# Four-layer attention and mixture-of-experts kernel: layer 0's weight casts, bias additions and down projections are placed elsewhere

**Profile.** How to read it: one execution, slowest core, us unless ns; L and a number is a source line. 1 busy time by engine, 2 the same in 40 slices (tenths; PEclk the granted TensorE clock), 3 DMA queues, 4 the chain that set the end, 5 groups by cost and what they waited for, 6 DMA issues and landing times. The chain is left out here.

```text
span 557.5 us, 12984 instructions
## 1 busy us (share of the span) xinstructions
PE 456.0 (82%) x4941; PEld 301.7 (54%) x4941; DVE 376.1 (67%) x908; ACT 316.1 (57%) x599; POOL 154.5 (28%) x130
## 2 busy tenths in 40 slices
PE   2759868899999998788777876986867978976997
PEld 0326635566766665356544543663634545753796
DVE  4755565987777787796657764757595766779332
ACT  4369954556655556756463458883724457723452
POOL 5519861000000000571033536670324420000000
PEclk9789978999999999899998999997879899999999
DMA  6417800000230000441071602620714100000001
GB/s 214 120 18 203 283 9 1 2 2 1 36 118 1 3 1 1 128 125 30 3 174 20 151 2 57 187 77 1 164 30 121 34 1 2 2 2 1 2 2 39
DMA packets 16774, 32.98 MB, mean 59 GB/s; under 512 B 2805, under 2 KB 5382, under 8 KB 16714
## 3 DMA queue, kind: packets, MB, share of 16 engines
q1 hardware_dynamic: 16714, 32.16, 21.3%
HBM read 29.40 MB, written 0.66 MB: 54 GB/s over the span
## 5 line engine op out<-in xcount | busy, mean ns | idle before, releaser
L671 ACT ACTIVATE work<-work 128x512 f16<-128x512 f32 x100 | 62.4, 624 | 32.5 <-DVE work L1571 31.7
L415 POOL TENSOR_TENSOR rstd<-veps,expo 128x4 f32<-128x4 f32 x16 | 16.6, 1038 | 209.3 <-DVE veps L1305 209.3
L454 POOL TENSOR_TENSOR work<-work 128x512 f16<-128x512 f32 x36 | 44.7, 1242 | 95.9 <-ACT work L671 79.1
L1562 DVE TENSOR_TENSOR work<-bank,work 128x512 f32<-128x512 f32 x64 | 44.1, 689 | 36.2 <-PE bank L768 24.9
L665 ACT ACTIVATE work<-bank 128x512 f32<-128x512 f32 x64 | 38.1, 596 | 51.1 <-PE bank L768 50.9
L766 PE MATMUL bank<-WA,work 128*128 128x128 f16 x288 | 52.3, 220 | 8.1 <-DVE work L1579 8.1
L768 PE MATMUL bank<-WA,work 128*128 128x128 f16 x288 | 52.3, 220 | 0.0
L767 PE MATMUL bank<-WA,work 128*128 128x128 f16 x288 | 52.3, 220 | 0.0
L443 POOL TENSOR_TENSOR WA<-stage,WA 128x768 f16<-128x768 f32 (+1 forms) x27 | 44.8, 1659 | 23.8 <-ACT WA L578 22.3
L766 PE MATMUL bank<-xT,WA 128*128 128x512 f16 x128 | 50.0, 391 | 1.1 <-issue 1.1
L767 PE MATMUL bank<-xT,WA 128*128 128x512 f16 x128 | 49.9, 390 | 0.0
(11 more groups left out here) (225 smaller groups left out, 1193.3 us busy)
## 6 DMA issues: line engine op xcount, KB each, us to landing
stage<-in_ffn_w SPq DMA_DIRECT2D x34, 384.0 KB, 3.6
CB<-comb_scratch SPq DMA_DIRECT2D x16, 384.0 KB, 7.4
CB<-in_fside SPq DMA_DIRECT2D x8, 512.0 KB, 4.8
KM<-KT SPq DMA_DIRECT2D x64, 32.0 KB
CB<-comb_scratch SPq DMA_DIRECT2D x8, 256.0 KB, 4.1
WB<-in_attn_w SPq DMA_DIRECT2D x1, 576.0 KB, 5.3
X<-in_x SPq DMA_DIRECT2D x1, 512.0 KB, 4.3
WB<-in_ctxT SPq DMA_DIRECT2D x1, 512.0 KB, 5.3
```

The source lines that it names most:

```text
L454: pool.tensor_tensor(hl[:, u % 4, :], h32[u % 2], hh[:, u % 4, :], ALU.subtract).then_inc(s["hl_done"], 1)
L671: act.activation(hh[:, v % 4, :], h32[v % 2], ACT.Copy).then_inc(s["hh_done"], 1)
L1562: tt(h32[u % 2], bank[2 + u % 2][:, :], gated[u % 2], ALU.mult).then_inc(s["h32_done"], 1)
```

**Starting point.**

| what | value |
|---|---|
| time, median of 3 runs | 560.6 us (560.05 to 560.9) |
| the profiled execution's own time | 559.2 us |
| its span in the trace | 557.5 us |
| TensorE busy | 456.0 us (82%) |
| VectorE busy | 376.1 us (67%) |
| ScalarE busy | 316.1 us (57%) |
| GpSimd busy | 154.5 us (28%) |
| chain that ended last: largest shares | TensorE 17%, VectorE 14%, ScalarE 9% |

**Task.**

```python
x = x + jnp.tanh(g_xattn[0]) * _L0_xattn_ref(_layernorm(x), ctx, ctx, Wq, bq, Wk, bk, Wv, bv, Wo, bo)
x = x + jnp.tanh(g_ffn[0]) * _L0_ffn_ref(_layernorm(x), ...)
...
# attention ends with: return out @ Wo.T + bo
# layer 1's scores get + spatial_bias + directional_bias
def _swiglu(flat, gate_w, up_w, down_w):          # layer 0: a shared expert and 7 routed ones, width 512
    return jax.nn.silu(flat @ gate_w.T) * (flat @ up_w.T) @ down_w.T
# layers 1 and 2: 16 experts of width 64 and a shared one of width 128
h = jax.nn.silu(xf @ w1[e].T + b1[e]) * (xf @ w3[e].T + b3[e])
y = y + gatew[:, e:e + 1] * (h @ w2[e].T + b2[e])
```

**Modification.** In layer 0 the downs run three units behind the gates (two before). Eight of layer 0's sixteen grains are cast beside its attention, one to a tile; the other eight and layer 1's five are cast at units 8 to 29 and 38 to 50 of layer 0's feed-forward. The first four bias additions of layer 1 run when unit 33, 36, 53 and 56 has its high half, and not at the head of the feed-forward. GpSimd adds the output bias, which VectorE has multiplied with the gate's tanh once at the start. In layers 1 and 2 the product of a routed expert is written to PSUM, over the up projection, and multiplied with its routing weight from there. The cores of the diff:

```diff
-TURN_AT = 2
+TURN_AT = 3
+CAST_AT = list(range(8, 32, 3)) + list(range(38, 53, 3))
+BIAS_AT = (33, 36, 53, 56)
...
-SPLIT_AT = [[range(2 * p, 2 * p + 2) for p in range(TILES)],
-            [range(GRAIN_AT[1] + a, GRAIN_AT[1] + b) for a, b in ((0, 1), (1, 2), (2, 3), (3, 4), (4, 4), (4, 5), (5, 5), (5, 5))],
+SPLIT_AT = [[range(p, p + 1) for p in range(TILES)],
+            [range(0)] * TILES,
...
# GpSimd, in each attention
+                    if p == 1 and l < 3:
+                        pool.wait_ge(s["xn_ready"], 4 * l + 2)
+                        pool.wait_ge(s["bo_scaled"], 1)
+                        pool.tensor_tensor(X[:, :, :], X[:, :, :], bc_mid(BO[:, l, :], TILES), ALU.add
+                                           ).then_inc(s["bo_added"], 1)
+                        pool.wait_ge(s["bo_added"], l + 1)
...
                 if l == 0:
-                    for p in range(4):
-                        add_bias(p)
+                    for n in range(len(CAST_AT)):
+                        low_grain(TILES + n)
+                        for p in range(len(BIAS_AT)):
+                            if n + 1 == sum(c < BIAS_AT[p] for c in CAST_AT):
+                                pool.wait_ge(s["hh_done"], BIAS_AT[p])
+                                add_bias(p)
# ScalarE, in the feed-forward
-                    if l == 0 and u == 0:
+                    if l == 0 and u in CAST_AT:
+                        high_grain(TILES + CAST_AT.index(u))
+                    if l == 0 and u == 1:
                         normalise_tokens(2 * l + 1, 1)
# TensorE, in the feed-forward
-                for u in range(UNITS[l] + 2):
+                for u in range(UNITS[l] + (2 if l else 3)):
...
+                    if l == 0 and u == TURN_AT + 1:
+                        slice_out(u - 3)
                     if 1 <= u < UNITS[l]:
                         slice_in(l, u)
...
-                    if l == 0 and u == 4:
+                    if l == 0 and u == TURN_AT + 2:
                         logits(l)
-                    if u >= 2:
+                    if l and u >= 2:
                         slice_out(u - 2)
+                    if l == 0 and u >= 3 and u != TURN_AT + 1:
+                        slice_out(u - 3)
# VectorE
+                tt(BO[:, 0:3, :], BO[:, 0:3, :], bc_last(TG[:, 0:3], D), ALU.mult).then_inc(s["bo_scaled"], 1)
...
-                        link(stt(X[:, :, :], bc_mid(BO[:, l, :], TILES), TG[:, l:l + 1], X[:, :, :],
-                                 ALU.mult, ALU.add))
...
-                    ins = stt(h32[u % 2], bank[2 + u % 2][:, :], b3, gated[u % 2], ALU.add, ALU.mult)
+                    up = bank[2 + u % 2][:, :]
+                    ins = stt(up if c else h32[u % 2], up, b3, gated[u % 2], ALU.add, ALU.mult)
                     if c:
                         link(ins)
...
-                        ins = tt(h32[u % 2], h32[u % 2], CB[:, j, :], ALU.mult)
+                        ins = tt(h32[u % 2], up, CB[:, j, :], ALU.mult)
...
-                    if u == 0 and l == 0:
+                    if u == 1 and l == 0:
                         centre_tokens(2 * l + 1, 1)
...
-                    if u >= 3:
-                        sums(u - 3)
+                    late = 4 if l == 0 and u < NEXT_AT[0] else 3
+                    if u >= late:
+                        sums(u - late)
```

More of the change, by code:

```diff
@@ L57 @@
 GRAIN_AT = [next(n for n, g in enumerate(GRAINS) if g[0] == l) for l in range(LAYERS)]
-SPLIT_AT = [[range(2 * p, 2 * p + 2) for p in range(TILES)],
-            [range(GRAIN_AT[1] + a, GRAIN_AT[1] + b) for a, b in ((0, 1), (1, 2), (2, 3), (3, 4), (4, 4), (4, 5), (5, 5), (5, 5))],
+SPLIT_AT = [[range(p, p + 1) for p in range(TILES)],
+            [range(0)] * TILES,
             [range(GRAIN_AT[2] + 2 * p, min(GRAIN_AT[2] + 2 * p + 2, len(GRAINS))) for p in range(TILES)],
             [range(0)] * TILES]
-assert [n for layer in SPLIT_AT for r in layer for n in r] == list(range(len(GRAINS)))
+assert [n for r in SPLIT_AT[0] for n in r] + [TILES + i for i in range(len(CAST_AT))] == list(range(GRAIN_AT[2]))
+assert [n for layer in SPLIT_AT[1:] for r in layer for n in r] == list(range(GRAIN_AT[2], len(GRAINS)))
 def unit(l, u):
@@ L232, in build @@
         gate_done up_done silu_done h32_done hh_done hl_done down_done sum_done sum_read
-        ident16_made ident_b_made tokens_hi tokens_lo places_ready seats_made gathered xg_hi xg_lo seats_turned seats_kept
+        bo_scaled bo_added ident16_made ident_b_made tokens_hi tokens_lo places_ready seats_made gathered xg_hi xg_lo seats_turned seats_kept
         logits_read shares share_ready inner_done inner_hi inner_lo slots_done slots_hi slots_lo moe_done moe_added""".split()
@@ L360, in _ @@
             place_keys(0)
-            for n in range(STAGES, GRAIN_AT[1]):
+            for n in range(STAGES, TILES + STAGES):
                 load_grain(n)
@@ L364, in _ @@
                 load_fside(p)
+            for n in range(TILES + STAGES, GRAIN_AT[1]):
+                load_grain(n)
             place_keys(1)
-            for n in range(GRAIN_AT[1], GRAIN_AT[1] + STAGES):
+            for n in range(GRAIN_AT[1], GRAIN_AT[2]):
                 load_grain(n)
-            for p in range(4, TILES - 1):
+            for p in range(4, TILES):
                 load_fside(p)
-            load_grain(GRAIN_AT[1] + STAGES)
-            load_fside(TILES - 1)
             for n in range(GRAIN_AT[2], GRAIN_AT[2] + STAGES):
@@ L1262, in prepare @@
                 step(dve.tensor_copy(QM[:, :], qm8[:, :]))
+                dve.wait_ge(s["tanh_made"], 1)
+                tt(BO[:, 0:3, :], BO[:, 0:3, :], bc_last(TG[:, 0:3], D), ALU.mult).then_inc(s["bo_scaled"], 1)
                 link(ts(base[:, :, :], pad8[:, :, :], NEG, None, ALU.mult))
@@ L1378, in add_out @@
                     i = TILES * l + p
+                    if p == 0 and l < 3:
+                        dve.wait_ge(s["bo_added"], l + 1)
                     dve.wait_ge(s["y_done"], i + 1)
```

**After the run.**

| | before | changed |
|---|---|---|
| time, median | 560.75 us (560.05 to 562.41, 4 runs) | 545.78 us (545.32 to 546.82, 4 runs) |
| span of the profiled execution | 557.5 us | 543.6 us |
| VectorE busy | 376.1 us | 372.3 us |
| GpSimd busy | 154.5 us | 158.6 us |

A forecast was written before the change was run, and what follows sets the result against it. The prediction took ScalarE to bound layer 0's attention, TensorE its feed-forward's middle and VectorE layer 1's attention; 3 + 3 - 1.5 + 3 + 1 = 8.5 us, taken as about 8, gave 552.5 us, range 546 to 560.5.

The forecast's parts named there:

- Two smaller terms, of the attentions: Attention stages: 3 us won in layer 0, and 2.5 us in layer 1 with 0.5 us in layer 2.
- The products of layers 1 and 2 in PSUM: Layers 1 and 2: second multiplication, 0.88 us on average, reads PSUM instead of SBUF; 1 us won.
- the cover: Layers 1 and 2: the second multiplication lies on the chain, but TensorE covers part, leaving 1 us won.
- The feed-forward of layer 0: Layer 0's feed-forward: 3 us won at its head, 1.5 us lost in its middle.
- The head: Head of layer 0's feed-forward: moving bias additions that stretch VectorE's subtraction, plus a third unit of distance, wins 3 us.
- The middle: Middle of layer 0's feed-forward: added casts and GpSimd work fit beneath a full TensorE, but bursts leak; 1.5 us lost.
- The third unit of distance: Head of layer 0's feed-forward: extra distance for the downs, counted with the moved bias additions in 3 us won.
- The strongest way to a slower time: Middle of layer 0's feed-forward: 17 insertions cost 1 us each, about 567 us; slower by over 0.2% given 0.11.
- Layer 0's attention: Layer 0's attention: one cast less per tile takes ScalarE's 4.4 us to TensorE's 4.0 us, eight tiles, 3 us won.
- Layers 1 and 2, attention: Attention of layers 1 and 2: five casts leave layer 1, output bias goes to GpSimd; 2.5 and 0.5 us won.

**Why the prediction was right in direction and too small.**

Forecast was 552.5 us with a range from 546 to 560.5 us. The time was 545.78 us, 0.2 us under the range: 15 us won where 8 were forecast. The main cause of the surplus is in layers 1 and 2: with the experts' product in PSUM their multiplications no longer wait for GpSimd, which was worth 8.2 us. The second is layer 0's feed-forward, 7.6 us, where three things moved together. In it, the head is the time from the end of attention to unit 8's silu, and the middle the time from there to unit 62's. Two smaller terms, of the attentions, were forecast too large. Times of a stage are from one trace each.

**The products of layers 1 and 2 in PSUM: 8.2 us, forecast 1 us.** This term was the most mis-sized. With only this undone the changed kernel took 552.3 us for 544.1 us on the same chip. In ten traces, five of either kind, the units of the two layers and the step between them differ by 6.3 us on average; where the other 2 us lie isn't shown. The forecast took the mean of the first fifteen multiplications in layer 1, 0.88 us, and then assumed that TensorE covers most of it. Over both layers the mean was 0.97 us, now 0.69: 32 x 0.28 = 9.0 us. So the step that failed is the cover: most of the time saved on VectorE showed in the kernel. In these layers a unit is a chain through VectorE, ScalarE, GpSimd and TensorE, with two buffers, and the multiplication is a link of it; ScalarE waited 31.7 us for this one operation before, and 23.1 us after. What it collides with is the kernel's own work, GpSimd's low half of the unit ahead (mean 1.24 us before, 1.16 us now).

**The feed-forward of layer 0: 7.6 us, forecast 1.5 us (3 won at the head, 1.5 lost in the middle).** The head won 9.6 us, the middle lost 2.0 us. The middle was forecast well: 11 us more on VectorE and 27 us more on GpSimd in 110 to 200 us, and TensorE still at 90.00 of 90.00 us. The head is the term that was mis-sized, for each of its two parts: the four bias additions moved away alone took it from 26.9 to 22.4 us, the third unit of distance alone to 24.2 us, and both together to 17.3 us. The forecast counted the low-half subtraction of 1.76 us; beside it a four-column operation ahead of the second half's normalisation took 1.75 us for 0.15 us, and TensorE waited up to 3.08 us. The head's trace before also has the lower of TensorE's clock levels in two stretches (granted clock 0.54 in 70 to 76 us and 0.72 in 82 to 88 us, 1.00 in both now), at which 512-column matmuls start 0.43 us apart for 0.22 us. The first of these began before the bias additions did, so that part isn't their doing. The distance is worth 4.1 us without any help of the clock: with two units for three in the changed kernel the head took 21.4 us for 17.3 us, at a granted clock of 1.00 in both.

**The third unit of distance does little alone and carries the rest.** The forecast named it as a help at the head. On the kernel before it won 3.4 us alone (557.02 for 560.46 us). The later bias additions alone lost 0.4% (564.14 for 561.32 us); together with the distance they brought the kernel to 553.8 us. Taken from the changed kernel, the distance cost 2.2 to 2.5 points of the ratio, 12 to 14 us, and the middle of the layer rose from 117.4 to 127.1 us. The strongest way to a slower time that the forecast named was a leak of about 1 us for each of 17 insertions in the middle. With two units it is there in kind: the middle took 127.1 us for 115.4 us before, 11.7 us lost, of which the four bias additions alone lost 7.4 us, so that the thirteen casts are left with about 4 us. Three units stop most of it (117.4 us). Added in this order, distance 3.4 us, bias additions 3.2 us and products 8.2 us make 14.8 of 16.4 us on that chip; in another order the first two would get other shares. The 1.6 us that are left are for the casts and the output bias; each by itself wasn't measured apart from this.

**Layer 0's attention: 3 us forecast, 0.6 us in the trace.** The step that failed is that ScalarE, busy 5.80 of 6.00 us, sets the stage at 4.4 us a tile, and that one cast less brings it to TensorE's 4.0. The first five tiles' results were added to X 4.0 us apart already before (ends at 50.3, 54.3, 58.3, 62.3 and 66.3 us), and are 4.0 us apart now (51.5 to 67.4 us). TensorE was busy 5.76 of 6.00 us there, so the casts filled time in which ScalarE wasn't the limit. The clock blurs what is left, since the changed kernel's trace has a longer stretch at the lower level at the start of the stage:

```profile
33.00:44.00 11.00, 8.26 (x74) 3.72 (x74) 6.53 (x13) 7.15 (x15) 4.37 (x3) 0.85 0.17 42
```

```profile
33.00:44.00 11.00, 8.86 (x55) 4.14 (x56) 6.39 (x14) 5.25 (x11) 3.54 (x2) 0.53 0.10 21
```

The first is before, the second changed: granted clock 0.85 and 0.53. Two other traces have nearly the same clock there (0.81 and 0.79, then 1.00): the kernel before with its bias additions later took 36.7 us for the stage, the changed kernel with its bias additions at the head 35.4 us, 1.3 us less. With the casts put back beside attention the stage took 39.4 us in the trace and the whole kernel 547.5 us, which its interval doesn't tell from the changed kernel; what the casts alone are worth is open.

**Layers 1 and 2, attention: 3 us forecast, 0.6 us in the trace.** Layer 1's won 1.6 us for 2.5; it took 42.6 us in all four traces with the old placing and 41.0 to 41.2 us in all six with the new. Layer 2's lost 1.0 us where 0.5 were to be won. There no cast left, and only the output bias went from VectorE to GpSimd. The loss is the clock's: the changed kernel with its bias additions at the head has the same output bias on GpSimd, and took 40.2 us, as before. Its row, below that of the changed kernel:

```profile
334.00:344.00 10.00, 7.75 (x84) 5.23 (x80) 5.57 (x13) 7.49 (x15) 8.09 (x6) 0.83 0.64 189
```

```profile
334.00:344.00 10.00, 7.45 (x102) 4.91 (x99) 6.14 (x14) 8.49 (x16) 9.46 (x7) 1.00 0.62 190
```

So the step that failed for layer 2 is that the output bias's 1.27 us on VectorE set the stage's length: at the full clock it took 40.2 us with that addition on either engine.

**What to carry to other kernels.**

When GpSimd works beside VectorE, look at each VectorE operation with two SBUF operands for a longest value several times its median, and give it one operand in PSUM if the value can lie there: here that was one line and half of the win (8.2 of 16.4 us). Before work is moved into a stage whose first engine is full, ask for the longest single delay that it makes and whether the buffers between the engines span it; a mean busy time doesn't tell. A part that measures nothing or a loss alone, as the later bias additions did, can still be worth its place once the slack is there.

**What the runs showed of the hardware.**

Four columns on VectorE took 1.75 us for 0.15 us while GpSimd ran 2.35 us operations: a short operation waits as a long one does. The stretched subtraction of the kernel with two units of distance (2.83 us) is about its own 0.68 us and nearly the whole of the GpSimd operation beside it (2.35 us). It began at 153.04 us, just behind a GpSimd addition that ran from 152.97 to 155.32 us, and ended 0.55 us after that. So it waited, and didn't share. This isn't one pair: in the kernel before 14 of the 32 multiplications of layers 1 and 2 were stretched, and in the changed kernel 14 of the 64 low halves of layer 0; each of them began within a GpSimd operation that reads SBUF and ended 0.55 us after it. The operations that read one operand from PSUM, 42 of which ran beside GpSimd in the changed kernel, never took over 0.69 us. Nor did an addition with two SBUF operands at 14.9 us, before, beside a GpSimd memset, which only writes: 0.69 us.

The Trainium skill, "SBUF — State Buffer", section "Who interferes with whom", says that issue order, not the shape of the operation, decides who blocks; the trace agrees in the pair at 153 us, where GpSimd's 2.35 us is its usual time. It agrees the other way round too: before, a GpSimd addition that began at 82.97 us, within a VectorE subtraction, took 2.69 us for 2.35 us.

TensorE's granted clock fell at different places from kernel to kernel though the code there was the same: in layer 2's attention it was 0.83 over 334 to 344 us in the changed kernel, and 1.00 in the one that differs from it only in layer 0. The stage took 41.2 us and 40.2 us, and 41.1 to 42.1 us in all five traces with the lower clock. A stage of one trace can differ by 1 to 2 us by this alone.
